# Two GpSimd subtractions of a recurrent gate phase carried out on VectorE, with a new order of the step

## The chip, the cores and the metric

One NeuronCore of a Trainium2 chip runs the program. The metric is the device time of one execution in microseconds (us). Before the change it is 1267.15 us, the median of 3 runs (1265.28 to 1267.27).

## The reference

The input is 128 graphs of 128 nodes with 128 features and an adjacency for each. The first layer is a graph network with a gated update, the second a mixture of experts that takes two of eight experts for each node. Cut to what matters:

```python
# first layer, on layernorm(x)
gi, gh = x_in @ w_ih.T + b_ih, x @ w_hh.T + b_hh
r, z = sigmoid(gi_r + gh_r), sigmoid(gi_z + gh_z)
nn_ = tanh(gi_n + r * gh_n)
gru = (1.0 - z) * nn_ + z * x          # = nn_ + z * (x - nn_)
x = x + gru
# second layer, on layernorm(x)
probs = softmax(flat @ router_w.T)
topk_probs, topk_idx = top_k(probs, 2) # normalised to their sum
out = einsum('ne,nec->nc', gates, y)   # expert outputs, weighted
x = x + out
```

## The kernel before

The program has stages. A states phase computes convolution spectra and message passing for 32 steps of 4 graphs and saves the states to HBM. A short phase makes the spectral products. Then comes the **gates phase**, which the change touches: 32 steps of 4 graphs (512 nodes) again. It loads the states (768 KB a step) and the spectra, computes the gated update, adds it to x, normalises each row a second time, routes each node to two experts, and scatters each node's row (260 words of 4 bytes) into HBM at its place in the expert order. A last phase runs the experts on tiles of 256 sorted rows.

In the gates phase every engine has a body written out by hand, `gates_body`, in which the group of graphs g is at a different stage of a software pipeline: `st.has(-k)` guards the work on the group that is k steps behind. The bodies run in program order on their engine, and the engines meet only at semaphores (`after` and `after_apart` are waits). A Fori loop runs most of the 32 steps, four steps a turn; the first and last ones are straight code.

What each engine does in a step, with lines of the kernel before:

- **PE** (TensorE): the inverse transform of the convolution into bank 0 (L1536 to L1539); the router's logits of group -4 (L1545); 18 products of the gates (`product`, L1520 to L1522), then nine more that need `yl`; the rank matmuls of group -4 (L1568 to L1571); the transposes of `xn2` (L1577) and of `gru` (L1583).
- **ACT** (ScalarE): the tanh of r, z and the candidate `nn` (L959, L961, L964) for group -1; `y` and `yh` (L968, L970); `lexp` of group -4 (L975); `xn2` of group -3 (L984); `hn`; `xn2`'s high half (L992); the copy of `xn2T` (L995).
- **DVE** (VectorE): x plus update, `x2` of group -2 (L1191), which writes into `rows[lane]`, one of four buffers, and so waits until the four scatters of the group that used the buffer before, group -6 of this step, have landed; `rhn` (L1196), `npre` (L1199), `ysum` (L1205); `nbias` (L1210); maxima and their places (L1215, L1220) with `negmax` (L1218) between; `yl` (L1225); `picks` (L1230); `zd` and `gru` (L1238, L1245); small sums of the routing (L1234 to L1269), of which L1258 writes the two gate weights; last `stats` of group -2 (L1044 and L1048, a helper that the states phase uses too).
- **POOL** (GpSimd): two indirect scatters of group -5 (L846); `dxn`, the difference of x and the candidate (L853); two more scatters (L846); `xn2l`, the low half of the normalised rows (L858); the variance plus epsilon (L862) and its power -0.5 (L864), once `stats` are ready.
- **SP**'s queue issues the loads. It runs a step ahead: spectra (L677, L679) after the inverse transform, x (L681) after `x2`, the states (L654) after `dxn`, then two transposing loads of expert weights (L687) that need nothing.

```python
after(dve, scattered[l], st.turn(-2, LANES) * GB * 16)   # before x2
...
after_apart(sp, dxn_ready, st.g(-2) + 1)                 # before the load of the states
```

Of the kernel before, what the change touches and what calls it, by code (L numbers as in the profile page):

```python
# [81 lines left out]
def build(nc, x, adj, w_se, b_se, conv1_w, bn1_g, bn1_b, bn1_m, bn1_v, conv2_w, bn2_g, bn2_b, bn2_m, bn2_v,  # L82
# [25 lines left out]
    with ExitStack() as ctx:  # L108
# [636 lines left out]
        def _(pool):  # L745
# [143 lines left out]
        def _(act):  # L889
# [64 lines left out]
            def gates_body(st):  # L954
# [16 lines left out]
                if st.has(-4):  # L971
                    after(act, lshift_ready, g(-4) + 1)
                    after(act, slots_ready, g(-5) + 1)
                    for b in range(GB):
                        ins = act.activation(lexp[:, b, :], top[:, b, :], ACT.Exp, bias=negmax[:, b:b + 1])  # L975
                    ins.then_inc(lexp_ready, 1)
                if st.has(-3):
                    p = st.side(-3)
                    after(act, ln2_rstd, g(-3) + 1)
                    after(act, xn2T_ps, g(-4) + 1)  # L980
                    after(act, xn2l_ready, g(-4) + 1)
                    r = rows[st.lane(-3, LANES)]
                    for b in range(GB):
                        ins = act.activation(xn2[:, b, :], r[:, b, X2:X2 + P], ACT.Identity, bias=nbias[p][:, b:b + 1], scale=rstdb[p][:, b:b + 1])  # L984
                    ins.then_inc(xn2_ready, 1)
                if st.has(0):
# [40 lines left out]
        def _(dve):  # L1027
# [147 lines left out]
            def gates_body(st):  # L1175
# [7 lines left out]

                if st.has(-2):
# [7 lines left out]
                if st.has(-1):  # L1192
                    after(dve, hn_ready, g(-1) + 1)
                    after(dve, rt_ready, g(-1) + 1)
                    after(dve, npre_ready, g(-2) + 1)
                    dve.scalar_tensor_tensor(out=rhn, in0=rt, scalar=1.0, in1=hn, op0=ALU.add, op1=ALU.mult).then_inc(rhn_ready, 1)  # L1196
                    after(dve, rhn_ready, g(-1) + 1)
                    after(dve, nn_ready, g(-2) + 1)
                    dve.scalar_tensor_tensor(out=npre, in0=bank[3][:, :], scalar=1.0 / WS, in1=rhn, op0=ALU.mult, op1=ALU.add).then_inc(npre_ready, 1)  # L1199
# [7 lines left out]
                if st.has(-3):  # L1207
                    p = st.side(-3)
                    after_apart(dve, ln2_power, g(-3) + 1)
                    dve.scalar_tensor_tensor(out=nbias[p], in0=mvb[p][:, :, 0], scalar=-1.0, in1=rstdb[p], op0=ALU.mult, op1=ALU.mult).then_inc(ln2_rstd, 1)  # L1210
                if st.has(-4):
# [6 lines left out]
                    dve.tensor_scalar(negmax, top[:, :, 0], -1.0, None, ALU.mult).then_inc(lshift_ready, 1)  # L1218
                    for b in range(GB):
                        ins = dve.max_index(topi[:, b, :], top[:, b, :], logits[:, b, :])  # L1220
                    indices = mark(ins)
                if st.has(0):
                    after(dve, yh_ready, g(0) + 1)
                    after(dve, gates_ps, g(-1) + 1)
                    dve.tensor_tensor(yl, y, yh, ALU.subtract).then_inc(yl_ready, 1)  # L1225
                if st.has(-4):
                    p = st.side(-4)
                    after_apart(dve, pick_step, indices)
# [4 lines left out]
                    after_apart(dve, lexp_ready, g(-4) + 1)  # L1233
                    summed = mark(dve.tensor_reduce(lsum, lexp, AX.X, ALU.add))  # L1234
# [4 lines left out]
                if st.has(-4):  # L1239
                    after_apart(dve, pick_step, summed)  # L1240
                    second_added = mark(dve.scalar_tensor_tensor(out=den, in0=lsum, scalar=1e-9, in1=lexp[:, :, 1], op0=ALU.mult, op1=ALU.add))
# [4 lines left out]
                if st.has(-4):  # L1246
                    p, r = st.side(-4), rows[st.lane(-4, LANES)]
                    after_apart(dve, pick_step, second_added)
                    both_added = mark(dve.scalar_tensor_tensor(out=lrec, in0=den, scalar=1.0, in1=lexp[:, :, 0], op0=ALU.mult, op1=ALU.add))
                    after_apart(dve, picks_ready, g(-4) + 1)  # L1250
                    counted = mark(dve.tensor_reduce(pickedsum, picks[p].rearrange("p b k e -> p k e b"), AX.X, ALU.add))
                    after_apart(dve, pick_step, both_added)
                    inverted = mark(dve.reciprocal(dinv, lrec))
                    after(dve, rank_ps, g(-4) + 1)
                    placed = mark(dve.tensor_tensor(rank_of, picks[p], rank, ALU.mult))
                    after_apart(dve, pick_step, inverted)
                    for k, at in enumerate((G1, G2)):
                        dve.scalar_tensor_tensor(out=r[:, :, at], in0=lexp[:, :, k], scalar=1.0 / WS, in1=dinv, op0=ALU.mult, op1=ALU.mult)  # L1258
                    mark(dve.tensor_tensor(carry[:, :, :], carry[:, :, :], pickedsum, ALU.add))
                    after_apart(dve, pick_step, placed)  # L1260
                    found = mark(dve.tensor_reduce(slotf, rank_of, AX.X, ALU.add))
# [4 lines left out]
                if st.has(-4):  # L1266
                    after_apart(dve, pick_step, found)
                    dve.tensor_copy(rows[st.lane(-4, LANES)][:, :, D1].bitcast(I32), slotf[:, :, 1])
                    dve.tensor_copy(slot[st.lane(-4, LANES)], slotf[:, :, 0]).then_inc(slots_ready, 1)  # L1269
                if st.has(-2):  # L1270
                    l, p = st.lane(-2, LANES), st.side(-2)
                    r = rows[l]
                    after_apart(dve, x2_ready, g(-2) + 1)
                    after(dve, xn2_ready, g(-4) + 1)
                    stats(lambda b: r[:, b, X2:X2 + P], bn6b, mvb[p], ln2_step, g(-2), ln2_stats)

# [91 lines left out]
        def _(pe):  # L1368
# [158 lines left out]
            def gates_body(st):  # L1527
# [31 lines left out]
                if st.has(0):  # L1559
                    after(pe, yl_ready, g(0) + 1)  # L1560
                    for gate, o in ((0, 1), (1, 2), (2, 3)):
                        ins = product(bank[o][:, :], gate * 3, yh, yl, False, True)
                    ins.then_inc(gates_ps, 1)
                if st.has(-4):
# [7 lines left out]
                    ins.then_inc(rank_ps, 1)  # L1572
                if st.has(-3):
# [116 lines left out]
```

## Time and profile before

| what | value |
|---|---|
| time before, median of 3 | 1267.15 us |
| the profiled execution's own time | 1274.59 us |
| its span (first to last instruction) | 1272.8 us |
| PE busy | 1105.0 us, 87% |
| VectorE busy | 977.9 us, 77% |
| ScalarE busy | 755.6 us, 59% |
| GpSimd busy | 687.8 us, 54% |
| gates phase | about 351 to 771 us of the span |

Busy time includes time in which an instruction that has begun is held up. In the timeline each row is one instruction or a run of like ones, with its start and its duration; what stands in square brackets is the engine's idle time just before it and what ended that. SPq is SP's queue, whose rows are the issue of a load and not its travel.

### The profile page before, as it was taken

To read this page: it belongs to the slowest core of one execution; us is meant where nothing else is said; L and a number is where in the kernel's file an instruction comes from. 1 tells how busy PE (TensorE), PEld (TensorE's weight loads), DVE (VectorE), ACT (ScalarE), POOL (GpSimd) and SP (SyncE) were. 2 spreads that over 40 slices of the span, in tenths; PEclk is the share of its full clock that TensorE was granted. 3 is DMA by queue.
4 is the path that set the end of the run, shared out by engine and by line. 5 is a ranking of instruction groups with operands and counts; after the bars stand their busy time and mean duration, and the time that the engine had idled before them with its cause. 6 is when DMAs were issued, how large, how long until landed. Compare 5 with 4: busy or idle time off the path is not lost.

```text
span 1272.8 us, 37021 instructions
## 1 busy us (share of the span) xinstructions
PE 1105.0 (87%) x9558; PEld 820.3 (64%) x9559; DVE 977.9 (77%) x3404; ACT 755.6 (59%) x1784; POOL 687.8 (54%) x761
## 2 busy tenths in 40 slices
PE   4999999889999888889788648999999769999994
PEld 2777777657845545445444335788888658888884
DVE  4688888676548898899998853788888648888884
ACT  2788888684346665665656533566666436666663
POOL 4154555204415676666766761566666526666665
PEclk9999999998999899898999858999999979999998
DMA  6966666453656656556564137988878535555452
GB/s 169 251 208 204 220 194 206 164 124 106 193 191 174 170 158 178 170 166 182 161 173 136 47 108 181 207 198 221 220 197 215 126 88 118 129 131 125 115 137 61
DMA packets 288539, 207.55 MB, mean 163 GB/s; under 512 B 149959, under 2 KB 265138, under 8 KB 288466
## 3 DMA queue, kind: packets, MB, share of 16 engines
q1 hardware_dynamic: 270962, 161.52, 47.8%
q0 software_dynamic: 17504, 45.13, 11.5%
q8 instruction: 37, 0.61, 0.2%
q14 instruction: 36, 0.29, 0.1%
HBM read 94.56 MB, written 88.67 MB: 144 GB/s over the span
## 4 chain that ended last, share of the span: by engine, by line
PE 56%; issue 13%; DVE 11%; DMA 8%; POOL 7%; ACT 2%; SPq 2%; DVEq 0%; POOLq 0%; ACTq 0%
PE bank L1626 7%; PE bank L1628 6%; PE bank L1627 6%; DMA routed<-work,spare 4%; PE bank L1641 3%; PE bank L1640 3%; PE bank L1642 3%; PE bank L1448 3%; POOL routed L846 2%; PE bank L1520 2%; PE bank L1522 2%; PE bank L1521 2%; PE bank L1416 2%; PE bank L1435 2%; PE bank L1431 2%
## 5 line engine op out<-in xcount | busy, mean ns | idle before, releaser
L1003 ACT ACTIVATE slots<-bank 128x256 f32<-128x256 f32 x426 | 163.3, 383 | 209.4 <-PE bank L1628 198.3
L1322 DVE SCALAR_TENSOR_TENSOR slots<-bank,slots 128x256 f32<-128x256 f32 x426 | 178.7, 420 | 112.6 <-ACT slots L1003 105.0
L1626 PE MATMUL bank<-slots,spectral 128*128 128x256 f16 x852 | 237.2, 278 | 32.1 <-DMA slots<-joined 15.8
L1627 PE MATMUL bank<-slots,spectral 128*128 128x256 f16 x852 | 236.4, 277 | 0.0
L1628 PE MATMUL bank<-slots,work 128*128 128x256 f16 x852 | 236.4, 277 | 0.0
L880 POOL DMA_INDIRECT joined<-work,slots x142 | 141.2, 994 | 119.3 <-issue 71.2
L880 POOL DMA_INDIRECT out_dram<-work,slots x142 | 141.3, 995 | 102.6 <-issue 57.5
L1008 ACT ACTIVATE slots<-slots 128x256 f16<-128x256 f32 x426 | 174.3, 409 | 6.6 <-DVE slots L1322 6.6
L1328 DVE TENSOR_TENSOR slots<-slots 128x256 f16<-128x256 f32 x426 | 176.5, 414 | 2.0 <-issue 2.0
L1640 PE MATMUL bank<-spectral,slots 128*128 x852 | 153.1, 220 | 8.0 <-DVE work L1343 8.0
L846 POOL DMA_INDIRECT routed<-work,spare x128 | 139.4, 1089 | 33.0 <-issue 32.8
L1641 PE MATMUL bank<-work,slots 128*128 x852 | 151.9, 220 | 0.0
L1642 PE MATMUL bank<-spectral,slots 128*128 x852 | 151.6, 220 | 0.0
L1626 PEld LDWEIGHTS bank<-slots,spectral 128*128 x852 | 84.0, 99 | 57.0 <-issue 40.6
L1628 PEld LDWEIGHTS bank<-slots,work 128*128 x852 | 84.8, 100 | 12.1 <-issue 0.2
L1640 PEld LDWEIGHTS bank<-spectral,slots 128*128 128x128 f16 x852 | 83.8, 98 | 13.7 <-issue 12.0
L1627 PEld LDWEIGHTS bank<-slots,spectral 128*128 x852 | 84.8, 100 | 7.5
L964 ACT ACTIVATE work<-work,coef 128x512 f32<-128x512 f32 x32 | 23.1, 722 | 110.3 <-DVE work L1199 110.3
L1343 DVE SCALAR_TENSOR_TENSOR work<-bank,work 128x128 f32<-128x128 f32 x284 | 85.3, 341 | 0.9 <-PE bank L1642 0.9
L1641 PEld LDWEIGHTS bank<-work,slots 128*128 128x128 f16 x852 | 83.6, 98 | 3.0
L1642 PEld LDWEIGHTS bank<-spectral,slots 128*128 128x128 f16 x852 | 83.7, 98 | 0.0
L1520 PE MATMUL bank<-slots,gwh 128*128 128x512 f16 x192 | 76.4, 398 | 1.8 <-DVE work L1199 1.6
(259 smaller groups left out, 2943.7 us busy)
## 6 DMA issues: line engine op xcount, KB each, us to landing
saved_states<-slots SPq DMA_DIRECT2D x32, 768.0 KB, 4.7
slots<-saved_states SPq DMA_DIRECT2D x32, 768.0 KB, 4.6
work<-routed SPq DMA_DIRECT2D x71, 260.0 KB
xring<-in_x_dram SPq DMA_DIRECT2D x64, 256.0 KB, 2.9
work<-joined SPq DMA_DIRECT2D x71, 130.0 KB
conv_spectrum<-xring SPq DMA_DIRECT2D x33, 256.0 KB, 2.3
work<-in_adj_dram SPq DMA_DIRECT2D x32, 256.0 KB, 3.6
work<-conv_spectrum SPq DMA_DIRECT2D x32, 256.0 KB
```

Of the source, the lines that this page charges most:

```text
L846: pool.indirect_dma_start(routed, bass.IndirectOffsetOnAxis(ap=slot[p][:, b:b + 1], axis=0), rows[p][:, b, 0:ROW], None).then_inc(scattere ...
L880: pool.indirect_dma_start(to, bass.IndirectOffsetOnAxis(ap=dest[d][:, b:b + 1], axis=0), tile[l][:, b, X2:X2 + width], None).then_inc(lane ...
L1003: act.activation(act1[c], h1_of(st, 0, c), ACT.Silu, scale=1.0 / WS).then_inc(act1_ready, 1)
L1008: act.activation(hidh[st.side(off)][c], hid[c], ACT.Copy).then_inc(hidh_ready, 1)
L1322: dve.scalar_tensor_tensor(out=hid[c], in0=h3_of(st, off, c), scalar=1.0 / WS, in1=act1[c], op0=ALU.mult, op1=ALU.mult).then_inc(hid_ready, 1)
L1328: dve.tensor_tensor(hidl[s][c], hid[c], hidh[s][c], ALU.subtract).then_inc(hidl_ready, 1)
L1626: pe.matmul(o, hi[:, at], xh, start=True, stop=False)
L1627: pe.matmul(o, hi[:, at], xl, start=False, stop=False)
L1628: ins = pe.matmul(o, lo[:, at], xh, start=False, stop=True)
L1640: pe.matmul(o, hidh[s][c][:, cols], w2h[:, at], start=c == 0 and b == 0, stop=False)
L1641: pe.matmul(o, hidh[s][c][:, cols], w2l[:, at], start=False, stop=False)
L1642: ins = pe.matmul(o, hidl[s][c][:, cols], w2h[:, at], start=False, stop=c == EC - 1 and b == GT - 1)
```

## The change

- `dxn` (x minus candidate) and `xn2l` (low half) move from POOL to DVE. `xn2l` is now computed one step later, at the start of DVE's step.
- POOL keeps scatters, variance and power. It issues two scatters, then waits for `stats` and computes variance and power, then issues the other two.
- DVE's step has a new order: `xn2l`, `nbias`, `rhn`, `npre`, then `x2`, `ysum`, maxima and places, **then `stats` in the middle of the step**, `yl`, `negmax`, `picks`, `dxn`, `zd`, `gru`, and the small sums together at the end; `slots_ready` comes after the gate weights.
- ACT does `xn2` before `lexp`, and PE does the rank matmuls before the nine products that need `yl`.

```diff
 # POOL
-                scatter(range(GB // 2))
-                if st.has(-1):
-                    after(pool, nn_ready, g(-1) + 1)
-                    after(pool, zd_ready, g(-2) + 1)
-                    pool.tensor_tensor(dxn, xT[st.lane(-1, LANES)], nn, ALU.subtract).then_inc(dxn_ready, 1)
-                scatter(range(GB // 2, GB))
-                if st.has(-3):
-                    r16 = rows[st.lane(-3, LANES)][:, :, XN:ROW].bitcast(F16)
-                    after(pool, xn2h_ready, g(-3) + 1)
-                    pool.tensor_tensor(r16[:, :, P:2 * P], xn2, r16[:, :, 0:P], ALU.subtract).then_inc(xn2l_ready, 1)
+                scatter(range(0, 2))
                 if st.has(-2):
                     p = st.side(-2)
                     after_apart(pool, ln2_stats, g(-2) + 1)
...
                     pool.tensor_tensor(rstdb[p], varpb, half[:, :], ALU.pow).then_inc(ln2_power, 1)
+                scatter(range(2, 4))
 # ACT: the block of lexp (st.has(-4)) moves behind the block of xn2 (st.has(-3))
 # PE: the block of the rank matmuls (st.has(-4)) moves ahead of the products of yl
 # DVE
+                if st.has(-4):
+                    r16 = rows[st.lane(-4, LANES)][:, :, XN:ROW].bitcast(F16)
+                    after(dve, xn2h_ready, g(-4) + 1)
+                    dve.tensor_tensor(r16[:, :, P:2 * P], xn2, r16[:, :, 0:P], ALU.subtract).then_inc(xn2l_ready, 1)
...
+                if st.has(-2):
+                    l, p = st.lane(-2, LANES), st.side(-2)
+                    r = rows[l]
+                    after_apart(dve, x2_ready, g(-2) + 1)
+                    after(dve, xn2_ready, g(-4) + 1)
+                    stats(lambda b: r[:, b, X2:X2 + P], bn6b, mvb[p], ln2_step, g(-2), ln2_stats)
                 if st.has(0):
                     after(dve, yh_ready, g(0) + 1)
                     after(dve, gates_ps, g(-1) + 1)
                     dve.tensor_tensor(yl, y, yh, ALU.subtract).then_inc(yl_ready, 1)
...
+                if st.has(-1):
+                    after(dve, nn_ready, g(-1) + 1)
+                    after(dve, zd_ready, g(-2) + 1)
+                    dve.tensor_tensor(dxn, xT[st.lane(-1, LANES)], nn, ALU.subtract).then_inc(dxn_ready, 1)
```

How the change moves instructions, as a list of each engine's program; in square brackets are the semaphores that an instruction waits for. First POOL in the loop, one step before:

```order
L846 DMA routed<-work,spare 152064x260 [waits slots_ready,xn2l_ready]
L846 DMA routed<-work,spare 152064x260
L853 TENSOR_TENSOR work<-slots,work 128x512 [waits zd_ready,nn_ready]
L846 DMA routed<-work,spare 152064x260 [waits slots_ready,xn2l_ready]
L846 DMA routed<-work,spare 152064x260
L858 TENSOR_TENSOR work<-work 128x4x128 [waits xn2h_ready]
L862 TENSOR_SCALAR spare<-spare 128x4 [waits ln2_stats]
L864 TENSOR_TENSOR spare<-spare,half 128x4 [waits ln2_variance]
```

and one step now (L853 is now the variance, L855 the power):

```order
L846 DMA routed<-work,spare 152064x260 [waits slots_ready,xn2l_ready]
L846 DMA routed<-work,spare 152064x260
L853 TENSOR_SCALAR spare<-spare 128x4 [waits ln2_stats]
L855 TENSOR_TENSOR spare<-spare,half 128x4 [waits ln2_variance]
L846 DMA routed<-work,spare 152064x260 [waits slots_ready,xn2l_ready]
L846 DMA routed<-work,spare 152064x260
```

The two large subtractions are gone, and the third and fourth scatter now stand behind the wait for `ln2_stats`. DVE from `x2` to `gru` in the loop, now:

```order
L1199 TENSOR_TENSOR work<-bank,xring 128x4x128 [waits scattered1,x_landed1,gruT_ps]
L1205 SCALAR_TENSOR_TENSOR work<-bank,coef,slots 128x512 [waits yh_ready,states_landed3,conv2_ps]
L1211 MAX spare<-bank 128x8 [waits logits_ps]
...
L1215 MAX_INDEX spare<-spare,bank 128x8 x3
L1036 BN_STATS spare<-work 128x6 [waits xn2_ready,x2_ready]
...
L1040 BN_AGGR spare<-spare 128x2 x3
L1226 TENSOR_TENSOR work<-work 128x512 [waits gates_ps,yh_ready]
L1229 TENSOR_SCALAR spare<-spare 128x4
L1232 TENSOR_TENSOR spare<-enum,spare 128x4x8 [waits pick_step]
...
L1238 TENSOR_TENSOR work<-slots,work 128x512 [waits zd_ready,nn_ready]
L1242 SCALAR_TENSOR_TENSOR work<-work 128x512 [waits zt_ready,dxn_ready]
L1246 SCALAR_TENSOR_TENSOR work<-work 128x512 [waits gruT_ps,zd_ready]
```

and where `stats` and `x2` stood before, over the border of two steps:

```order
L1268 CAST work<-spare 128x4 [waits pick_step]
L1269 CAST spare<-spare 128x4
L1044 BN_STATS spare<-work 128x6 [waits xn2_ready,x2_ready]
...
L1048 BN_AGGR spare<-spare 128x2 x3
L1191 TENSOR_TENSOR work<-bank,xring 128x4x128 [waits scattered1,x_landed1,gruT_ps]
L1196 SCALAR_TENSOR_TENSOR work<-work 128x512 [waits npre_ready,rt_ready,hn_ready]
```

`stats` has moved from the end of the step to a place four operations behind `x2`; five instructions that read two tensors in SBUF (L1226, L1232, L1238, L1242, L1246) follow it.

## Rows read from the trace of the kernel before

**Rows 1.** Windows in the gates phase: length, busy us (count) of PE, PEld, DVE, ACT, POOL, PE clock, DMA.

```profile
500.00:550.00 50.00, 43.83 (x264) 23.63 (x262) 43.75 (x180) 29.39 (x67) 34.05 (x34) 0.93 0.57 166
```

**Rows 2.** The chain of waits, 350 to 780 us: start, us, what.

```profile
403.39 6.57 DMA routed<-work,spare
...
428.82 5.49 DMA routed<-work,spare
...
550.97 4.82 DMA routed<-work,spare
```

**Rows 3.** Timeline, VectorE and GpSimd, around 548 to 556 us: start, duration, instruction.

```profile
548.13 1.54 DVE L1230 TENSOR_TENSOR spare<-enum,spare 128x32 f16<-128x32 f32 x2
548.23 1.28 POOL L853 TENSOR_TENSOR work<-slots,work 128x512 f32<-128x512 f32 x1
...
551.67 1.59 DVE L1258 SCALAR_TENSOR_TENSOR work<-spare 128x4 f32<-128x4 f32 x2
...
551.97 1.18 POOL L858 TENSOR_TENSOR work<-work 128x512 f16<-128x512 f32 x1
...
555.38 0.23 POOL L862 TENSOR_SCALAR spare<-spare 128x4 f32<-128x4 f32 x1 [2.23 <-DVE spare L1048]
```

**Rows 4.** Timeline of VectorE and GpSimd, one step from 555.8 us.

```profile
555.79 1.04 POOL L864 TENSOR_TENSOR spare<-spare,half 128x4 f32<-128x4 f32 x1 [0.18 <-POOL spare L862]
555.80 0.69 DVE L1191 TENSOR_TENSOR work<-bank,xring 128x512 f32<-128x512 f32 x1 [0.62 <-DMA routed<-work,spare]
...
557.03 1.10 POOL L846 DMA_INDIRECT routed<-work,spare  x1 [0.20 <-issue]
...
558.44 0.96 POOL L846 DMA_INDIRECT routed<-work,spare  x1 [0.30 <-issue]
...
559.00 1.74 DVE L1218 TENSOR_SCALAR spare<-spare 128x4 f32<-128x4 f32 x1 [0.16 <-DVE spare L1215]
...
560.65 0.08 DVE L1220 MATCH_VALUE_LOAD spare<-spare,bank 128x8 f32 x1
...
561.23 0.67 DVE L1225 TENSOR_TENSOR work<-work 128x512 f16<-128x512 f32 x1
...
564.43 1.18 DVE L1258 SCALAR_TENSOR_TENSOR work<-spare 128x4 f32<-128x4 f32 x2
...
566.14 0.87 DVE L1044 BATCH_NORM_STATS2 spare<-work 128x6 f32<-128x128 f32 x4
567.16 0.38 DVE L1048 BATCH_NORM_AGGREGATE spare<-spare 128x2 f32<-128x6 f32 x4
567.46 0.66 DVE L1191 TENSOR_TENSOR work<-bank,xring 128x512 f32<-128x512 f32 x1
```

**Rows 5.** Timeline of SP's queue: the load of the states.

```profile
549.83 0.36 SPq L654 DMA_DIRECT2D slots<-saved_states  x1
```

**Rows 6.** Timeline: two GpSimd instructions that begin inside a VectorE instruction.

```profile
544.05 0.68 DVE L1196 SCALAR_TENSOR_TENSOR work<-work 128x512 f32<-128x512 f32 x1
544.17 1.46 POOL L864 TENSOR_TENSOR spare<-spare,half 128x4 f32<-128x4 f32 x1 [0.18 <-POOL spare L862]
...
562.12 0.68 DVE L1238 SCALAR_TENSOR_TENSOR work<-work 128x512 f32<-128x512 f32 x1
562.15 1.49 POOL L846 DMA_INDIRECT routed<-work,spare  x1 [0.30 <-issue]
```

**Rows 7.** Timeline: `x2` (L1191) at the ends of two stretches, and the phase's end.

```profile
410.08 0.69 DVE L1191 TENSOR_TENSOR work<-bank,xring 128x512 f32<-128x512 f32 x1 [2.43 <-DMA routed<-work,spare]
...
664.24 0.69 DVE L1191 TENSOR_TENSOR work<-bank,xring 128x512 f32<-128x512 f32 x1
...
730.90 0.96 POOL L846 DMA_INDIRECT routed<-work,spare  x1 [0.30 <-issue]
...
734.33 0.66 DVE L1191 TENSOR_TENSOR work<-bank,xring 128x512 f32<-128x512 f32 x1
...
744.65 0.16 DVE L1210 SCALAR_TENSOR_TENSOR spare<-spare 128x4 f32<-128x4 f32 x1 [4.37 <-POOL spare L864]
```

More of the change, by code:

```diff
@@ L970, in gates_body @@
                     act.activation(yh, ysum, ACT.Relu, bias=coef[:, SH2:SH2 + 1]).then_inc(yh_ready, 1)
[L971 to L976, printed above, removed]
                 if st.has(-3):
@@ L985, in gates_body @@
                     ins.then_inc(xn2_ready, 1)
+                if st.has(-4):
+                    after(act, lshift_ready, g(-4) + 1)
+                    after(act, slots_ready, g(-5) + 1)
+                    for b in range(GB):
+                        ins = act.activation(lexp[:, b, :], top[:, b, :], ACT.Exp, bias=negmax[:, b:b + 1])
+                    ins.then_inc(lexp_ready, 1)
                 if st.has(0):
@@ L1182, in mark @@
                     return g(-4) * PICK_STEPS + marks[0]
+                if st.has(-4):
+                    r16 = rows[st.lane(-4, LANES)][:, :, XN:ROW].bitcast(F16)
+                    after(dve, xn2h_ready, g(-4) + 1)
+                    dve.tensor_tensor(r16[:, :, P:2 * P], xn2, r16[:, :, 0:P], ALU.subtract).then_inc(xn2l_ready, 1)
+                if st.has(-3):
+                    p = st.side(-3)
+                    after_apart(dve, ln2_power, g(-3) + 1)
+                    dve.scalar_tensor_tensor(out=nbias[p], in0=mvb[p][:, :, 0], scalar=-1.0, in1=rstdb[p], op0=ALU.mult, op1=ALU.mult).then_inc(ln2_rstd, 1)
+                if st.has(-1):
+                    after(dve, hn_ready, g(-1) + 1)
+                    after(dve, rt_ready, g(-1) + 1)
+                    after(dve, npre_ready, g(-2) + 1)
+                    dve.scalar_tensor_tensor(out=rhn, in0=rt, scalar=1.0, in1=hn, op0=ALU.add, op1=ALU.mult).then_inc(rhn_ready, 1)
+                    after(dve, rhn_ready, g(-1) + 1)
+                    after(dve, nn_ready, g(-2) + 1)
+                    dve.scalar_tensor_tensor(out=npre, in0=bank[3][:, :], scalar=1.0 / WS, in1=rhn, op0=ALU.mult, op1=ALU.add).then_inc(npre_ready, 1)
                 if st.has(-2):
@@ L1191, in gates_body @@
                     dve.tensor_tensor(rows[l][:, :, X2:X2 + P], graphs(bank[6][:, :]), xring[:, l, :, :], ALU.add).then_inc(x2_ready, 1)
[L1192 to L1199, printed above, removed]
                 if st.has(0):
@@ L1206, in gates_body @@
                                              op0=ALU.mult, op1=ALU.add).then_inc(ysum_ready, 1)
[L1207 to L1210, printed above, removed]
                 if st.has(-4):
@@ L1217, in gates_body @@
                     after_apart(dve, pick_step, maxima)
-                    dve.tensor_scalar(negmax, top[:, :, 0], -1.0, None, ALU.mult).then_inc(lshift_ready, 1)
                     for b in range(GB):
@@ L1227, in gates_body @@
                     p = st.side(-4)
+                    dve.tensor_scalar(negmax, top[:, :, 0], -1.0, None, ALU.mult).then_inc(lshift_ready, 1)
                     after_apart(dve, pick_step, indices)
@@ L1232, in gates_body @@
                     ins.then_inc(picks_ready, 1)
-                    after_apart(dve, lexp_ready, g(-4) + 1)
-                    summed = mark(dve.tensor_reduce(lsum, lexp, AX.X, ALU.add))
+                if st.has(-1):
+                    after(dve, nn_ready, g(-1) + 1)
+                    after(dve, zd_ready, g(-2) + 1)
+                    dve.tensor_tensor(dxn, xT[st.lane(-1, LANES)], nn, ALU.subtract).then_inc(dxn_ready, 1)
                 if st.has(-1):
@@ L1238, in gates_body @@
                     dve.scalar_tensor_tensor(out=zd, in0=zt, scalar=1.0, in1=dxn, op0=ALU.add, op1=ALU.mult).then_inc(zd_ready, 1)
-                if st.has(-4):
-                    after_apart(dve, pick_step, summed)
-                    second_added = mark(dve.scalar_tensor_tensor(out=den, in0=lsum, scalar=1e-9, in1=lexp[:, :, 1], op0=ALU.mult, op1=ALU.add))
                 if st.has(-1):
@@ L1247, in gates_body @@
                     p, r = st.side(-4), rows[st.lane(-4, LANES)]
+                    after_apart(dve, picks_ready, g(-4) + 1)
+                    counted = mark(dve.tensor_reduce(pickedsum, picks[p].rearrange("p b k e -> p k e b"), AX.X, ALU.add))
+                    after_apart(dve, lexp_ready, g(-4) + 1)
+                    summed = mark(dve.tensor_reduce(lsum, lexp, AX.X, ALU.add))
+                    after(dve, rank_ps, g(-4) + 1)
+                    placed = mark(dve.tensor_tensor(rank_of, picks[p], rank, ALU.mult))
+                    after_apart(dve, pick_step, summed)
+                    second_added = mark(dve.scalar_tensor_tensor(out=den, in0=lsum, scalar=1e-9, in1=lexp[:, :, 1], op0=ALU.mult, op1=ALU.add))
+                    after_apart(dve, pick_step, placed)
+                    found = mark(dve.tensor_reduce(slotf, rank_of, AX.X, ALU.add))
                     after_apart(dve, pick_step, second_added)
                     both_added = mark(dve.scalar_tensor_tensor(out=lrec, in0=den, scalar=1.0, in1=lexp[:, :, 0], op0=ALU.mult, op1=ALU.add))
-                    after_apart(dve, picks_ready, g(-4) + 1)
-                    counted = mark(dve.tensor_reduce(pickedsum, picks[p].rearrange("p b k e -> p k e b"), AX.X, ALU.add))
+                    after_apart(dve, pick_step, counted)
+                    mark(dve.tensor_tensor(carry[:, :, :], carry[:, :, :], pickedsum, ALU.add))
                     after_apart(dve, pick_step, both_added)
                     inverted = mark(dve.reciprocal(dinv, lrec))
[L1254 to L1261, printed above, removed]
                     assert marks[0] == PICK_STEPS, marks[0]
@@ L1266, in gates_body @@
                 if st.has(-4):
+                    r = rows[st.lane(-4, LANES)]
                     after_apart(dve, pick_step, found)
                     dve.tensor_copy(rows[st.lane(-4, LANES)][:, :, D1].bitcast(I32), slotf[:, :, 1])
[L1269 to L1275, printed above, removed]
+                    dve.tensor_copy(slot[st.lane(-4, LANES)], slotf[:, :, 0])
+                    after_apart(dve, pick_step, inverted)
+                    for k, at in enumerate((G1, G2)):
+                        ins = dve.scalar_tensor_tensor(out=r[:, :, at], in0=lexp[:, :, k], scalar=1.0 / WS, in1=dinv, op0=ALU.mult, op1=ALU.mult)
+                    ins.then_inc(slots_ready, 1)
             gates_loop(dve, gates_body, 0)
@@ L1558, in gates_body @@
                     product(bank[3][:, :], 2 * 3 + 1, mh, ml, True, False)
[L1559 to L1563, printed above, removed]
                 if st.has(-4):
@@ L1572, in gates_body @@
                     ins.then_inc(rank_ps, 1)
+                if st.has(0):
+                    after(pe, yl_ready, g(0) + 1)
+                    for gate, o in ((0, 1), (1, 2), (2, 3)):
+                        ins = product(bank[o][:, :], gate * 3, yh, yl, False, True)
+                    ins.then_inc(gates_ps, 1)
                 if st.has(-3):
```

## The prediction

> **What bounds the kernel now.** I read the windows first, to find which engine fills the gates phase. None does: in 50 us PE is busy 43.8 us and VectorE 43.8 us [rows 1]. So a step is set by waits between engines, and I went to the chain of waits of this phase. It comes back ten times to one place: the last scatter of a group on its way to HBM, for 4.8 to 5.5 us (6.6 us for the first group), after which VectorE's `x2` may start [rows 2]. The timeline shows the rest. In `x2`'s own row VectorE has stood 0.62 us for that scatter [rows 4]. It also shows VectorE held twice a step: the two `picks` take 1.54 us beside GpSimd's `dxn`, and the two gate weights 1.59 us beside GpSimd's `xn2l`, each ending within 0.2 us of the end of the GpSimd instruction [rows 3]. Undisturbed each pair would need about 0.3 us, two times the 0.16 us of L1210 [rows 7]. From 410.08 to 664.24 us there are 21 steps of **12.10 us** [rows 7], while states and transposed weights are loaded. That number is what the change must beat.
>
> **What the change takes from VectorE.** Its step loses both holds, about 1.2 us each (1.54 and 1.59 less 0.3), 2.5 us together, and gains two subtractions of 0.65 us (the 0.67 us of `yl`, L1225, is the nearest row [rows 4]: the same 512 columns), 1.3 us. The step from 555.80 to 567.46 us was 11.66 us long with 1.6 and 0.9 us of such holds (L1218, L1258) [rows 4]. Without them and with the new work it is 11.66 - 2.5 + 1.3 = 10.5 us. This is the gain that is meant, 1.6 us a step against 12.10, if nothing else binds. The moves of `lexp` and `xn2` on ScalarE and of the rank matmuls on PE I put at nothing: both engines have idle time in the step, and the wait for the scatters covers it. If that cover were gone, the nine products behind `picks` would come about 0.5 us later.
>
> **The new loop.** The third and fourth scatters now stand behind the wait for `stats`, and `stats` stand behind `x2`, which waits for those scatters of the step before. So there is a loop of one step:
>
> x2 → ysum → maxima → places → stats → variance → power → scatter 3 → scatter 4 → landing → next x2.
>
> Before, `x2` also led to `stats`, but the round spanned two steps. Behind the power on GpSimd are queued scatters 3 and 4, for which the next `x2` waits; `nbias`, which waits for the power itself, comes only in the next step and is early. Its pieces now:
>
> - `x2` to the end of `stats`. From 555.80 (L1191) to 559.00 (L1218) is 3.20 us [rows 4]. It holds `rhn` and `npre`, 0.68 us each by the like L1196 [rows 6], and `nbias`, under 0.1, which now come ahead of `x2`. That leaves 1.8 us. Places: 560.65 to 561.23, 0.58 us. Statistics: 566.14 to 567.16 and 0.38, 1.4 us [rows 4]. Together **3.8 us**.
> - From there to the issue of scatter 4: 0.2 us to the variance, 0.23 and 0.18 us [rows 3, 4], power 1.04, 0.20 to scatter 3, and 1.41 from one scatter to the next (557.03, 558.44) [rows 4]: **3.25 us**.
> - Landing: 4.8 to 5.5 us from the issue of the fourth scatter [rows 2]. In the row of 550.97 the states' load was issued 1.14 us earlier, at 549.83 [rows 5], and the scatter's rows travel among it and the transposes. Now `dxn` ends about 1.9 us after `stats` and the load follows 0.3 us later, 1.05 us or more ahead of scatter 4. The company is the same, so I take **4.7 us**, a little under the rows because scatter 4 comes later into the burst.
>
> Undisturbed the loop is 3.8 + 3.25 + 4.7 = 11.75 us; with the landing at 5.3 it would be 12.35.
>
> **The holds turn round.** GpSimd's small instructions can be held by VectorE too. The power took 1.46 us where it began 0.12 us into L1196, which reads two tensors in SBUF, against 1.04 us elsewhere; a scatter took 1.49 us where it began inside L1238, against 0.96 us [rows 4, 6]. So one hold costs 0.4 to 0.5 us. Behind `stats` there now stand `yl`, `picks`, `dxn`, `zd`, `gru`, all of this kind. The variance begins 0.2 us into `yl` and waits until it ends: +0.45. The power meets `picks` or `dxn`, the third scatter meets `zd` or `gru`. No row shows these pairs; the bounds are 0 and three holds of 0.5, 1.5 us, and I take two, **0.9 us**, since the instructions leave hardly a gap there. The Trainium skill says the same of what meets: the page "GPSIMD Engine Reference" (Key points) says that GpSimd shares its SBUF interfaces with VectorE, with contention where VectorE has two SBUF inputs; by it alone each of the three would be held, a loop 0.5 us longer than mine.
>
> The loop then takes 11.75 + 0.9 = **12.65 us**. It is longer than VectorE's 10.5, so VectorE idles about 2 us before `x2`, and the freed time is given back there.
>
> **The sum.** Steady part: 21 x (12.65 - 12.10) = +11.6 us. Start: the first loaded step waits for `stats` before scatter 3 while its first landing is slow (6.57 us, [rows 2]); about +1.2. End, from 664.24 to 744.65 us [rows 7]: the load and transposes stop, and a landing takes at most 3.4 us (scatter at 730.90, `x2` at 734.33 without a wait for it), so the loop is 3.8 + 3.25 + 0.5 + 3.0 = 10.6 us against 11.7 on average before (734.33 less 664.24 is six steps). The first of them still carry loads, so I count 0.7 us for three steps, -2. And near the very end VectorE waited 4.37 us for the power [rows 7], which stands behind four scatters and `xn2l` in GpSimd's program; now the power follows `stats` at once: -4.37 + 0.65 for `xn2l`, -3.7. End together -6. Total 11.6 + 1.2 - 6 = **+6.8 us**. The profiled execution took 1274.59 us and would take 1281.4; its excess over the median, 7 us, I leave as it is, so the median goes from 1267.15 to **1274 us**, slower by 0.5%. A difference under 0.2% (2.5 us) a measurement of this kernel can't tell from none.
>
> **Rivals.**
> - *The loop binds without holds.* VectorE and GpSimd rarely meet. For it: the power at 555.79 ran beside L1191, which reads PSUM, unheld [rows 4], and some of the new neighbours are short. Against it: five two-tensor instructions in a row. Loop 11.75 to 12.3: 21 x (-0.35 to +0.2) + 1.2 - 6.5 = -12.7 to -1: 1254 to 1266 us. It decides if the sum of holds is under 0.2 us.
> - *The landing gets short, VectorE becomes the bound* (the other side). If scatters 3 and 4 pass the states' burst, the landing falls toward the 3.4 us of the unloaded steps, the loop is under 11.4 us and VectorE's order, 10.5 us plus waits for `rank` and tanh, some 11.0, sets the step: 21 x (-1.1) - 7 = -30: 1237 us. It decides below a landing of about 4 us. Against it are all the loaded pieces of the chain, 4.8 us or more [rows 2]. The Trainium skill would speak for it: "DMA: Bandwidth & Descriptors" (SWDGE vs HWDGE vs iDMA) says that an engine takes turns between the queues of software and hardware descriptors, so that a scatter would not wait for a whole burst; the rows show a wait of that length nonetheless.
> - *Holds add up.* Three holds and landings of 5.3: loop 13.0 to 13.3 us, 21 x 1.05 - 4 = +18: 1285 us.
> - *The holds on VectorE stay.* Variance and power hold VectorE's small instructions instead. Against it: L1191 ran 0.69 us beside the power [rows 4]. It would cost nothing while the loop binds.
>
> **Chances.** Forecast, loop 12.4 to 12.9 us (1269 to 1280): 0.40. No holds: 0.25. VectorE as the bound, wholly or nearly: 0.15. Holds add up: 0.20. Of these, faster by over 0.2% are the third, most of the second: 0.36. Within 0.2% (loop 12.2 to 12.45): 0.14. Slower: 0.50. The range leaves out a tenth on either side: from 1247, a loop of 11.4 us, to 1287.
>
> **What the profile after would show.** Right: `x2` idle before each start in the steady part, about 2 us, released by the scatters' DMA, and the power's row after `stats`, at more than 1.04 us; `picks` and gate weights at 0.3 us; steps near 12.6 us; a chain of DMA, `stats`, power and scatter in every step, where before it was every second. Wrong: steps of 11 us with `x2` unwaited, scatters landing within 4 us, or PE as what VectorE waits for.

## The result: faster by 1.5%, where slower by 0.5% was forecast

| | before | after |
|---|---|---|
| median (lowest to highest) of 4 runs each | 1267.14 us (1265.28 to 1267.27) | **1249.33 us** (1246.96 to 1250.12) |
| ratio, 95% interval | 1 | **0.9853** [0.9827, 0.988] |
| profiled execution, its span | 1274.59, 1272.8 | 1249.99, 1248.2 |
| 21 loaded steps, us each | 12.10 | 11.91 |
| VectorE busy | 977.9 | 959.2 |
| GpSimd busy | 687.8 | 626.5 |

Forecast were 1274 us and a chance of 0.50 for slower; 1249.33 us lies inside the range, on the other side of "no change".

The engines on the page of after:

```profile
PE 1096.0 (88%) x9558; PEld 817.9 (66%) x9559; DVE 959.2 (77%) x3468; ACT 758.2 (61%) x1784; POOL 626.5 (50%) x697
```

The same window as [rows 1], columns as there:

```profile
500.00:550.00 50.00, 43.33 (x263) 24.15 (x261) 43.06 (x203) 31.41 (x69) 24.93 (x24) 0.93 0.59 172
```

GpSimd is 9 us emptier in 50 us (34.05 before), and PE and VectorE are still not full. So waits between engines still set the step. The waits of 410 to 690 us (engine, line, releaser: us in total, times, longest us) and the chain of waits (start, us, what; one landing of many) name the loop:

```profile
POOL spare L853 <- DVE spare L1040: 90.1, 23, 5.1
...
DVE work L1199 <- DMA routed<-work,spare: 17.5, 16, 2.5
```

```profile
542.61 3.83 DMA routed<-work,spare
```

The variance (L853) waits for `stats` in every step, as forecast. `x2` (L1199) waited for the scatters in 16 of the 21 loaded steps, 17.5 us together, 0.83 us a step where the forecast had about 2; the chain passes through the landing in 15 of the 21, and in the others through PE or ScalarE. And a landing that took 4.82 to 5.49 us in [rows 2] now takes about 4 us. One step in the timeline of VectorE, GpSimd, PE and SP's queue:

```profile
546.46 0.69 DVE L1199 TENSOR_TENSOR work<-bank,xring 128x512 f32<-128x512 f32 x1 [1.10 <-DMA routed<-work,spare]
...
549.84 0.38 DVE L1040 BATCH_NORM_AGGREGATE spare<-spare 128x2 f32<-128x6 f32 x4
...
550.14 0.66 DVE L1226 TENSOR_TENSOR work<-work 128x512 f16<-128x512 f32 x1
...
550.42 0.49 POOL L853 TENSOR_SCALAR spare<-spare 128x4 f32<-128x4 f32 x1 [3.69 <-DVE spare L1040]
...
550.79 0.28 DVE L1232 TENSOR_TENSOR spare<-enum,spare 128x32 f16<-128x32 f32 x2
...
551.10 1.48 POOL L855 TENSOR_TENSOR spare<-spare,half 128x4 f32<-128x4 f32 x1 [0.18 <-POOL spare L853]
...
551.13 0.20 PE L1564 MATMUL bank<-spare,tri 128*128 128x64 f16 x1 [2.17 <-DVE spare L1232]
...
551.99 0.36 SPq L654 DMA_DIRECT2D slots<-saved_states  x1
...
552.78 1.32 POOL L846 DMA_INDIRECT routed<-work,spare  x1 [0.20 <-issue]
...
554.41 0.96 POOL L846 DMA_INDIRECT routed<-work,spare  x1 [0.31 <-issue]
...
558.20 0.69 DVE L1199 TENSOR_TENSOR work<-bank,xring 128x512 f32<-128x512 f32 x1 [0.20 <-DMA routed<-work,spare]
```

The loop's pieces can be read off: `x2` to the end of `stats` 546.46 to 550.22, **3.76 us** (forecast 3.8); from there to the issue of scatter 4 at 554.41, **4.19 us** (forecast 3.25 + 0.9 = 4.15); landing, from the issue of scatter 4 to the start of the `x2` that waits for it, 554.41 to 558.20, **3.79 us** (forecast 4.7). The three holds are there: variance 0.49 us against 0.23 in [rows 3], power 1.48 against 1.04 in [rows 4], scatter 3 at 1.32 us against 0.96, 1.06 us together. VectorE's own holds are gone: `picks` take 0.28 us against 1.54 in [rows 3]. The row shown is no exception: from `x2` to the issue of scatter 4 all 21 steps take 7.71 to 7.95 us. The mean of the 15 landings that the chain names from 410 to 649 us is 3.98 us, and 3.76 + 4.19 + 3.98 = 11.93 us, against a measured step of 11.91. One term of the loop is wrong, and it is the landing.

### The profile page after: what moved, and what is told of

Same layout as the page of the kernel before. It is cut to its first block, busy times and chain, and to the rows that moved or that the text cites. A ratio compares the mean times of both kernels' runs of the same rounds, so it can differ in the third digit from the quotient of the medians.

```text
span 1248.2 us, 37061 instructions
## 1 busy us (share of the span) xinstructions
PE 1096.0 (88%) x9558; PEld 817.9 (66%) x9559; DVE 959.2 (77%) x3468; ACT 758.2 (61%) x1784; POOL 626.5 (50%) x697
## 3 DMA queue, kind: packets, MB, share of 16 engines
q0 software_dynamic: 17504, 45.13, 11.6%
## 4 chain that ended last, share of the span: by engine, by line
PE 53%; issue 12%; DVE 12%; DMA 10%; POOL 7%; SPq 3%; ACT 2%; DVEq 0%; POOLq 0%; ACTq 0%
PE bank L1627 7%; DMA routed<-work,spare 6%; PE bank L1628 6%; PE bank L1629 6%; PE bank L1642 3%; PE bank L1641 3%; PE bank L1643 3%; PE bank L1449 3%; POOL routed L846 2%; DVE spare L1036 2%; PE bank L1417 2%; POOL out_dram L872 2%; PE bank L1436 2%; DVE spare L1215 2%; PE bank L1432 2%
## 5 line engine op out<-in xcount | busy, mean ns | idle before, releaser
L853 POOL TENSOR_SCALAR spare<-spare 128x4 f32<-128x4 f32 x32 | 16.2, 506 | 147.5 <-DVE spare L1040 147.5
L1523 PE MATMUL bank<-slots,gwl 128*128 128x512 f16 x192 | 72.7, 379 | 0.0
```

## Where the 17.8 us came from

The profiled execution of before lay 7 us over the median. A second profile of the same kernel took 1265.83 us, 1.3 us under the median; the table goes by that one. `x2` is L1191 there and L1199 after, the first `ysum` L1205 in both, L730 the first load of the expert phase. First the new profile of the kernel before, then after:

> The kernel before once more, for a second profile. The profile of before took 1274.6 us, 7 over its median, and its gates phase began 5.5 us later than in the profile of the changed kernel although nothing ahead of it was changed. Both theories expect a time near 1267 us and the first ysum near 348 us, so that the steps of the gates phase can be compared (12.1 us each in its loaded part).

```profile
347.87 0.75 DVE L1205 SCALAR_TENSOR_TENSOR work<-bank,coef,slots 128x512 f32<-128x512 f32 x1 [8.15 <-PE bank L1539]
...
404.03 0.69 DVE L1191 TENSOR_TENSOR work<-bank,xring 128x512 f32<-128x512 f32 x1 [2.18 <-DMA routed<-work,spare]
...
657.31 0.69 DVE L1191 TENSOR_TENSOR work<-bank,xring 128x512 f32<-128x512 f32 x1
...
728.65 0.66 DVE L1191 TENSOR_TENSOR work<-bank,xring 128x512 f32<-128x512 f32 x1
...
768.69 1.31 SPq L730 DMA_TRANSPOSE slots<-routed  x1
```

```profile
347.93 0.75 DVE L1205 SCALAR_TENSOR_TENSOR work<-bank,coef,slots 128x512 f32<-128x512 f32 x1 [7.38 <-PE bank L1540]
...
402.70 0.69 DVE L1199 TENSOR_TENSOR work<-bank,xring 128x512 f32<-128x512 f32 x1 [2.71 <-DMA routed<-work,spare]
...
652.82 0.69 DVE L1199 TENSOR_TENSOR work<-bank,xring 128x512 f32<-128x512 f32 x1 [1.31 <-DMA routed<-work,spare]
...
719.67 0.69 DVE L1199 TENSOR_TENSOR work<-bank,xring 128x512 f32<-128x512 f32 x1 [2.35 <-DMA routed<-work,spare]
...
754.98 1.31 SPq L730 DMA_TRANSPOSE slots<-routed  x1
```

| stretch | before, second profile | after | difference | forecast |
|---|---|---|---|---|
| first `ysum` to `x2` of group 4 | 56.16 | 54.77 | -1.4 | +1.2 |
| 21 loaded steps | 253.28 | 250.12 | -3.2 | +11.6 |
| the last 6 steps | 71.34 | 66.85 | -4.5 | -2 |
| to the first load of the experts | 40.04 | 35.31 | -4.7 | -3.7 |
| the expert phase (to span 1264.0, 1248.2) | 495.3 | 493.2 | -2.1 | 0 |

The sum is -15.9 us, and with +0.06 ahead of the phase -15.8, the difference of the spans (the medians lie 17.8 us apart). The steady part was forecast on the wrong side by 14.8 us, and the start by 2.6. The expert phase is untouched; in all the profiles here it takes between 489.4 and 498.7 us, so its -2.1 us isn't claimed for the change.

## Experiments

Two questions. Does the loop over scatters 3 and 4 bind, or an engine's own order? And from what is the landing reckoned: from the scatter's own issue, or from the loads that SP issues beside it? In the expectations of e1 and e2, theory A reckons the landing from the states' load and theory B from the scatter's own issue; in the others the letters stand for what is said there. Each ratio is against executions of before that were made beside that run (their medians lie between 1266.16 and 1269.88 us, for after 1267.14), so that ratios can be compared where two medians can't to the last microsecond.

| run | median us | ratio to before, 95% | loaded step, us |
|---|---|---|---|
| before again (one execution) | 1265.83 | | 12.06 |
| after | 1249.33 | 0.9853 [0.9827, 0.988] | 11.91 |
| e1 power twice | 1273.38 | 1.0030 [1.0012, 1.0047] | 12.73 |
| e2 states late | 1226.74 | 0.9666 [0.9641, 0.9692] | 10.76 |
| e3 four scatters ahead | **1214.51** | 0.9578 [0.9562, 0.9594] | 10.63 |
| f1 the two moves only | 1243.74 | 0.9802 [0.977, 0.9834] | 11.78 |
| f2 `dxn` alone moved | 1239.13 | 0.9764 [0.9732, 0.9796] | 11.44 |
| f3 e3 with e2 | 1216.16 | 0.9585 [0.9536, 0.9634] | 10.65 |
| f4 e3, old order on ACT and PE | 1220.79 | 0.9627 [0.9595, 0.9658] | 10.66 |
| g1 transposes first | 1227.59 | 0.9687 [0.9661, 0.9713] | 10.81 |
| g2 new order, no moves | 1307.87 | 1.0327 [1.0309, 1.0345] | 13.82 |

**e1: one more power in the loop.**

> The changed kernel with a second power (of a constant, into a place of its own) on GpSimd between the power and the third scatter, so that scatters 3 and 4 are issued some 1.05 us later. Theory A (the landing is set by the states' load: both kernels show it 5.7 to 6.5 us after that load's issue): the landing from scatter 4 falls by about 1 us to 2.8, the steps grow by under 0.3 us, and the time by at most 6 us, to 1255. Theory B (a scatter needs some 3.8 us from its own issue whatever else travels): every loaded step grows by 1.05 us, 21 x 1.05 = +22 us, 1271.

```diff
                     pool.tensor_tensor(rstdb[p], varpb, half[:, :], ALU.pow).then_inc(ln2_power, 1)
+                    pool.tensor_tensor(power_again, scale16[:, :].to_broadcast([P, GB]), half[:, :], ALU.pow)
                 scatter(range(2, 4))
```

```profile
548.93 0.36 SPq L655 DMA_DIRECT2D slots<-saved_states  x1
...
549.50 1.42 POOL L857 TENSOR_TENSOR spare<-weight_scale,half 128x4 f32<-128x4 f32 x1
...
552.51 1.01 POOL L847 DMA_INDIRECT routed<-work,spare  x1 [0.30 <-issue]
...
555.17 0.69 DVE L1201 TENSOR_TENSOR work<-bank,xring 128x512 f32<-128x512 f32 x1
```

24 us slower than after (22 us by the ratios); the step is 0.82 us longer. So the loop binds, and theory A's limit of 1255 us is passed by far. But the added 1.42 us didn't arrive in full: here scatter 4, issued 3.6 us after the load of the states, has landed within 2.66 us; in most steps `x2` starts some 4 us after it (mean 3.6). One of those:

```profile
564.30 1.01 POOL L847 DMA_INDIRECT routed<-work,spare  x1 [0.30 <-issue]
...
564.86 0.36 SPq L678 DMA_DIRECT2D work<-conv_spectrum  x1
...
568.45 0.69 DVE L1201 TENSOR_TENSOR work<-bank,xring 128x512 f32<-128x512 f32 x1 [2.57 <-DMA routed<-work,spare]
```

There the load of the next spectra is issued 0.56 us behind scatter 4; in the step with the short landing it is issued 2.21 us behind (554.72). So a late scatter seems to meet the next loads; no run tests that.

**e2: the states' load out of the way.** The load is issued behind the spectra of the next step, 6.85 us ahead of scatter 4 instead of 2.42. The two transposes stand behind it in SP's program and move with it: 5.65 and 4.37 us ahead of scatter 4 instead of 1.88 and 0.60.

> The changed kernel with the load of the states issued behind the load of the spectra, about 5 us after the scatters' turn, in place of 2.4 us ahead of scatter 4. Theory A: scatters land within 2.5 to 3.2 us of the issue of scatter 4 as in the steps without loads, the loop is 3.8 + 4.2 + 3 = 11 us against 11.9, 21 x -0.9 = -19 us: about 1230 us. Theory B: the landing stays near 3.8 us and the time within 5 us of 1249.

```diff
                     ...
+                    if not (st.bounded and st.g() < 1):
+                        load_states(st, -1)
...
-                if st.has(2) and not (st.bounded and st.g() < 0):
-                    load_states(st)
```

```profile
528.16 0.36 SPq L654 DMA_DIRECT2D slots<-saved_states  x1
...
535.01 0.96 POOL L846 DMA_INDIRECT routed<-work,spare  x1 [0.30 <-issue]
...
537.68 0.68 DVE L1199 TENSOR_TENSOR work<-bank,xring 128x512 f32<-128x512 f32 x1
```

Its waits of 410 to 640 us (VectorE):

```profile
DVE work L1199 <- DMA routed<-work,spare: 2.0, 4, 1.3
```

`x2` starts 2.67 us after scatter 4 and has waited for nothing, as in 17 of the 21 loaded steps; so 2.67 us is an upper bound of the landing. The step falls by 1.15 us to 10.76, near the 10.63 of e3, where no scatter is in the loop: now VectorE's own order sets it, and the loop, at most 3.76 + 4.19 + 2.67 = 10.62 us, is no longer above that. The instructions are the same as in after; only the times of the load and the transposes differ. The shorter landing is worth 22.6 us up to this next bound.

**e3: the scatters out of the loop.**

> The changed kernel with all four scatters ahead of variance and power, as they lay before. This cuts the loop x2, stats, power, scatters 3 and 4, x2. If that loop sets the step (theory A and B both), x2 no longer waits and VectorE's own order does, 10.6 to 11.0 us a step, 21 x -1.1 = -23 us: about 1226 us. A rival: the states' load, which follows dxn, or PE's order sets the step as well, and the time stays within 5 us of 1249.

```diff
-                scatter(range(0, 2))
+                scatter(range(0, 4))
                 ...
-                scatter(range(2, 4))
```

```profile
500.00:550.00 50.00, 45.03 (x307) 26.44 (x308) 46.60 (x209) 33.15 (x74) 26.85 (x29) 1.00 0.66 192
...
520.77 0.96 POOL L846 DMA_INDIRECT routed<-work,spare  x1 [0.30 <-issue]
...
523.14 0.36 SPq L654 DMA_DIRECT2D slots<-saved_states  x1
...
528.22 0.68 DVE L1198 TENSOR_TENSOR work<-bank,xring 128x512 f32<-128x512 f32 x1
```

The scatters wait for nothing that depends on the `stats` just made. Scatter 4 is issued 7.45 us before `x2`, which no longer waits for it; VectorE is busy 46.6 of 50 us, and no `x2` of the loaded steps waits: its own order is the bound, 10.63 us where the prediction's first sum had 10.5. At 1214.51 us this is the best version, 2.8% under the change and below the 1226 us expected: the loaded steps bring 27 us against after, and the last six, 58.90 us against 66.85, another 8.

**f3: both.** With nothing left to wait for the landing, shortening it should be worth nothing.

> The changed kernel with all four scatters ahead of the power and the states' load issued behind the spectra. Theory A: with four scatters ahead x2 waits for nothing, so that the place of the load no longer matters: within 4 us of 1214.5. Rival: loads and transposes in the way of each other still cost a step 0.3 us or more, and it is over 6 us faster or slower.

1216.16 us, the same as e3 within the intervals.

**f1 and f2: the moves without the new order.** POOL then runs variance and power and four scatters in a row, and `stats` stay at the end of VectorE's step.

> The kernel before with both subtractions on VectorE and nothing else changed: stats stay at the end of VectorE's step and all four scatters behind the power. Theory A (the loop through stats, power and the last two scatters holds the changed kernel back; the moves themselves are worth 1.4 us a step): VectorE's own order sets the step, 10.6 to 10.9 us, about 1225 us, so faster than the changed kernel. Theory B (the new order of the step is needed, since stats at the end put four scatters late): the step stays over 11.5 us and the time over 1245 us.

> The kernel before with dxn alone on VectorE; xn2l stays on GpSimd behind the scatters. One hold of VectorE (1.2 us) and one GpSimd instruction (1.28 us) between the scatters go, 0.65 us come. Theory A: the step falls by 0.6 to 1.2 us, about 1245 us. Theory B (holds of VectorE are hidden by its wait for the scatters): within 5 us of 1267.

```diff
 # POOL, in f1 and f2
-                if st.has(-1):
-                    after(pool, nn_ready, g(-1) + 1)
-                    after(pool, zd_ready, g(-2) + 1)
-                    pool.tensor_tensor(dxn, xT[st.lane(-1, LANES)], nn, ALU.subtract).then_inc(dxn_ready, 1)
 # DVE: the same four lines ahead of zd; in f1 xn2l moves too, to the start of the step
```

Two steps of f1 in the timeline:

```profile
515.12 1.42 POOL L846 DMA_INDIRECT routed<-work,spare  x1 [0.30 <-issue]
...
515.29 0.36 SPq L654 DMA_DIRECT2D slots<-saved_states  x1
...
521.52 0.69 DVE L1187 TENSOR_TENSOR work<-bank,xring 128x512 f32<-128x512 f32 x1 [1.39 <-DMA routed<-work,spare]
...
525.22 0.96 POOL L846 DMA_INDIRECT routed<-work,spare  x1 [0.30 <-issue]
...
527.73 0.36 SPq L654 DMA_DIRECT2D slots<-saved_states  x1
...
533.14 0.68 DVE L1187 TENSOR_TENSOR work<-bank,xring 128x512 f32<-128x512 f32 x1
```

The steps alternate: where scatter 4 is issued 0.17 us ahead of the load, `x2` can start only 6.40 us after it; where it is 2.51 us ahead, nothing waits. So the landing still holds every second step, and the 1225 us of theory A are missed by 19 us. In f2 `xn2l`, left on GpSimd, still holds the two gate weights once a step (0.3 us undisturbed):

```profile
504.88 1.01 DVE L1258 SCALAR_TENSOR_TENSOR work<-spare 128x4 f32<-128x4 f32 x2
```

and yet f2's median is 4.6 us under f1's. The two were measured beside the same executions of before, whose scatter makes the intervals overlap; their own do not (1238.06 to 1239.70 against 1242.92 to 1244.43). So in the old order moving `xn2l` as well was a small loss. The moves alone bring 2.0%, `dxn` alone 2.4%, the whole change 1.5%.

**g2: the new order without the moves.** `dxn` stands on GpSimd between the power and scatter 3, `xn2l` behind scatter 4.

> The new order of the step with both subtractions left on GpSimd: two scatters, variance and power, dxn, two scatters, xn2l. Theory: the loop x2, stats, power, scatters 3 and 4, x2 gets dxn (1.28 us and a gap) in it, some 1.4 us on the changed kernel's 11.9 less what the landing falls (it is near its floor of 2.5 already, so at most 1.0): 12.3 to 13.3 us, 21 steps, 1258 to 1285 us, so the order alone is no faster than the kernel before. Rival (the new order is what made the kernel faster): 1255 us or less.

```profile
515.48 1.26 POOL L859 TENSOR_TENSOR work<-slots,work 128x512 f32<-128x512 f32 x1
...
517.06 0.36 SPq L654 DMA_DIRECT2D slots<-saved_states  x1
...
518.74 0.96 POOL L846 DMA_INDIRECT routed<-work,spare  x1 [0.30 <-issue]
...
523.81 0.69 DVE L1203 TENSOR_TENSOR work<-bank,xring 128x512 f32<-128x512 f32 x1 [0.50 <-DMA routed<-work,spare]
```

3.3% slower, a step of 13.82 us, which is more than the 12.3 to 13.3 expected: the landing was taken for near its floor of 2.5 us. But the load waits for `dxn`, which is now late too; scatter 4 comes only 1.68 us after the load, and `x2` 5.07 us after that. The new order by itself is a loss, since it closes the loop, with `dxn` in it.

**g1: the same bytes, another order on SP.** The two transposes are issued ahead of the states.

> The changed kernel with the two transposing loads of a step issued ahead of the states' load, some 4 us before it, in place of behind it. Theory C (a scatter lands when the burst of loads around it has drained: about 6.1 us after the states' load while transposes follow it, never under 2.5 us from its own issue): the burst behind the states' load is the load alone, landing 5.2 to 5.5 us after it as in the two steps of before without transposes, the step 0.6 to 0.8 us shorter, 1231 to 1238 us. Rival (the landing is set by the states' load alone, or by the whole volume in the step): within 4 us of 1249.

```profile
531.47 0.37 SPq L654 DMA_DIRECT2D slots<-saved_states  x1
...
533.89 0.96 POOL L846 DMA_INDIRECT routed<-work,spare  x1 [0.30 <-issue]
...
536.58 0.69 DVE L1199 TENSOR_TENSOR work<-bank,xring 128x512 f32<-128x512 f32 x1
```

The scatter is issued 2.42 us after the load, exactly as in after, and has landed within 2.69 us instead of 3.79; `x2` waits in 4 of the 21 steps. Step 10.81 us, 1227.59 us: a little under the range of theory C, and the rival is out. With the load where it was, the landing is still at least 1.1 us shorter. So what made it long in after is not the load alone but what SP issues right behind it, the transposes, which here are issued 6.33 and 4.98 us ahead of scatter 4. e2 moved both and can't tell them apart.

**f4: the small reorders.** e3 with `lexp` ahead of `xn2` on ACT and the nine products ahead of the rank matmuls on PE, as before the change.

> The changed kernel with all four scatters ahead of the power, and lexp again ahead of xn2 on ScalarE and the rank matmuls again behind the nine products on PE, as before the change. I put these two moves at nothing; without the wait for the scatters to cover them: theory A within 4 us of 1214.5, rival (VectorE waits for rank or lexp, which then come later) slower by 0.3 to 0.8 us a step, 1222 to 1235 us.

One wait of 440 to 610 us, of e3 and then of f4:

```profile
ACT spare L975 <- DVE spare L1228: 3.4, 16, 0.3
```

```profile
ACT spare L966 <- DVE spare L1228: 28.0, 16, 1.8
```

With the old order ACT stands before `lexp` for `negmax`, 28.0 us against 3.4, but the loaded step is unchanged (10.66 and 10.63). 1220.79 us lies between the two expectations, 6 us over e3. Of the 8.6 us between the two profiles 7.2 lie in the last six steps (61.56 against 58.90) and in the stretch behind them (40.22 against 35.67). There f4's chain of waits passes twice through `lexp` and then `xn2` on ScalarE, where that of e3 passes through neither; what PE's order adds isn't parted from it.

## Why the prediction was wrong

- **The bound and the loop: right.** e1 (longer loop, +24 us), e2 (shorter landing, -22.6 us) and e3 (no loop, -34.8 us) show that the loop set the step. It is less tight than forecast: `x2` waited 0.83 us a step, not 2, and in 5 of 21 steps not at all.
- **VectorE's own order of 10.5 us: right.** e3, with the loop gone, takes 10.63.
- **`x2` to `stats`, `stats` to scatter 4, holds: right**, 3.76 and 4.19 us against 3.8 and 4.15. "The loop binds without holds" is out, though the time fell near its range: the holds add up to 1.06 us in the step shown.
- **The step that failed: "The company is the same, so I take 4.7 us."** The landing measured 3.98 us. 21 x 0.7 us = 15 us, the whole miss of the steady part. The landing was taken for a length reckoned from the scatter's own issue. Reckoned from the load of the states, with the transposes behind it, it hardly moves: `x2` can start 6.0 us after the load in before (549.83 [rows 5] to 555.80 [rows 4]), 6.2 us in after, 6.2 us in f1's waiting steps, and 6.75 us in g2, while scatter 4 is issued 0.17 us ahead of the load (f1), 1.14 behind (before), 1.68 (g2) and 2.42 (after). From the scatter's own issue those are 6.4, 4.8, 5.1 and 3.8 us. The means over all waiting loaded steps say the same: 6.2, 6.3, 6.6 and 6.4 us after the load, 6.3, 5.2, 4.9 and 4.0 after the scatter. So most of the delay of scatter 4, its holds among it, cost nothing.
- **Why it cost nothing** can be read from the bytes that each queue moves. In f1 scatter 4 is issued at 515.12, yet from 516 to 519 us only SP's queue moves bytes (0.65 MB, the load); the scatter's 0.13 MB go from 519 to 521, beside 0.40 MB of SP's. In before 0.72 MB of SP's go alone from 550.5 to 553.5, and the two scatters' 0.27 MB from 553.5 to 555. In after 0.67 MB go alone from 552.5 to 555, then 0.20 MB of the scatters beside 0.31 MB from 555 to 557, and their last 0.20 MB by 558.2. A scatter issued before the load's bytes are through gets nothing for being early, unless it is early enough to be through ahead of them, as in f1's other steps.
- **The offset** was forecast at "1.05 us or more"; it was 2.42. 0.94 us of the difference is scatter 4 coming later (4.19 us after `stats` against 3.25; the holds were not counted into the offset), 0.43 the load coming earlier (1.77 us after `stats` against 2.2). With the load as origin, the recorded numbers give a loop of 3.8 + 2.2 + 6.0 = 12.0 us, near the 11.91 measured; the 6.0 stood in [rows 4, 5].
- **Its limits.** The shortest landing of any scatter from 410 to 640 us is 2.4 to 2.5 us (after, f1, g2, e2, e3, g1), and in e1, 3.6 us behind the load, `x2` starts 2.66 or some 4 us after scatter 4, so that the step grows again: there the rule fails. No formula is claimed beyond these offsets.
- **The rival "the landing gets short"** named the mechanism that came, and "scatters landing within 4 us" was among the signs of being wrong; its price was too high: at 3.98 us the loop still binds, and VectorE takes over only with the landings of e2 and g1, at most some 2.7 us. "DMA: Bandwidth & Descriptors" of the Trainium skill (SWDGE vs HWDGE vs iDMA) says that an engine takes turns between the queues. The bytes above show turns behind the load, between scatters and transposes, and none while the load's own bytes move.
- **The end: right in size, -9.2 us** against the second profile of before (-7.7 against the first), forecast -6; **its cause in part not.** -3.7 us were forecast for the stretch behind the last `x2`, because the power no longer stands behind four scatters. It fell from 40.04 to 35.31 us. But e3, with four scatters ahead of the power, has 35.67 there, and f4, which differs from e3 by the reorders on ACT and PE alone, has 40.22. So the gain hangs on the reorders, which the prediction put at nothing: in the loaded steps they are worth nothing, here 4.6 us. That the number came out is luck.
- **The start** was forecast +1.2 and is -1.4: its landing, taken from the 6.57 us of [rows 2], took 4.72 us (chain of waits, from 397.86).

## What to carry to other kernels

Where a scatter travels among large loads, look whether its landing keeps its distance from their issue or from its own. Here, up to 2.4 us behind the load, it was theirs: delaying the scatter cost next to nothing, and one issued just ahead of the load (f1, 0.17 us) gained nothing; only 2.51 us ahead of it did nothing wait. Loads and transposes issued earlier (e2), or the transposes alone (g1), brought 22 us. Before a wait is put ahead of an instruction, ask who waits for what stands behind it: the two scatters here needed no `stats`, and left ahead of them (one line) they bring 2.8% more than the change did. And when a change has a good half and a bad half (moves -2.0%, order +3.3% alone), test the halves; the sum hides both.

## What was unexpected of the hardware

- VectorE's holds on GpSimd are small: in the step shown the variance takes 0.49 us instead of 0.23, the power 1.48 instead of 1.04, the scatter 1.32 instead of 0.96, each hold shorter than the 0.66 to 0.69 us of one VectorE instruction. GpSimd's 512-column subtraction holds a VectorE pair for nearly its whole length, 1.2 us [rows 3].
- The granted TensorE clock fell behind a wait. Windows inside the step of after shown above, columns as in [rows 1]:

```profile
549.00:551.00 2.00, 0.00 (x0) 0.00 (x0) 1.85 (x13) 1.81 (x6) 0.49 (x1) 1.00 0.29 86
...
552.00:553.80 1.80, 1.80 (x7) 0.58 (x6) 1.69 (x7) 0.88 (x2) 1.60 (x2) 0.55 0.45 106
```

PE stood idle for the 2 us before 551 (its wait for `picks` ended at 551.13), with the clock still at 1.00, the level of 2.4 GHz; about a microsecond after it had begun again, the clock was 0.55, nearly all of the stretch at the lower level of 1.2 GHz. Over 500 to 550 us it was 0.93 in after and 1.00 in e3. So part of e3's gain may be the clock's; no run parts the two.
